# The four modulation lines of an adaLN block in four column tiles of TensorE

### Which function is being tuned?

```python
mod = (silu(c) @ wmod).reshape(B, 6, 1, D)         # c [2, 256], wmod [256, 6 * 256]
sa, ca, ga, sb, cb, gb = (mod[:, n] for n in range(6))
ga = (2 * (ga >= 0) - 1) * maximum(abs(ga), 0.25)  # gb the same
h = layernorm(x) * (1 + ca) + sa                   # x [2, 2048, 256]
x = x + ga * attention(h)                          # 16 heads, keys of 16, values of 64
h = layernorm(x) * (1 + cb) + sb
x = x + gb * ffn(h)                                # fp4-quantized products, 256 -> 704 -> 256
```

### Which lines change?

The stationary of silu(c), two columns wide, is copied sixteen times side by side into a tile of 32 columns (`lines`) by one new VectorE operation early in the preparation. The four lines are then four products of 256 columns, each in a column tile of 32 columns of the array and so in its own 32 partitions of one PSUM quarter. The two lines with the clamp (ga, gb) lie in neighbouring column tiles, so that VectorE clamps both with one set of operations. Only one quarter is taken instead of two, which moves the later uses by one turn, and the store is four DMAs instead of one.

```diff
-        early += [("rows", n) for n in range(2)] if b == 0 else []
+        early += [("rows", 0)] if b == 0 else []
...
+        lines = sb("lines", [P, 2, 16, B])
...
-        mrow = region(v_sb, 12288, 4, D)
+        mrow = region(v_sb, 12288, D)
+        row_order = (0, 3, 1, 2)
...
-                    sp.wait_ge(*rows_made.past(1))
-                    sp.dma_start(rows_d.rearrange("v b d -> b v d"), mrow[0:B, :, :]).then_inc(rows_out.sem, 16)
+                    sp.wait_ge(*rows_made.past(0))
+                    for t, v in enumerate(row_order):
+                        sp.dma_start(rows_d[v], mrow[32 * t:32 * t + B, :]).then_inc(rows_out.sem, 16)
...
             pe.wait_ge(*got_mod2.past(0))
-            for n in range(2):
-                o = take_quarter(0, "rows", n)
-                for k in range(2):
-                    mm = pe.matmul(o[0:B, :], sc4[:, 1, k, :], wm[:, k, 512 + n * 512:1024 + n * 512],
-                                   start=(k == 0), stop=(k == 1))
-                mm.then_inc(rows_mm.sem)
+            pe.wait_ge(*lines_made.past(0))
+            o = take_quarter(0, "rows", 0)
+            for k in range(2):
+                for t, v in enumerate(row_order):
+                    mm = pe.matmul(o[32 * t:32 * t + 32, 0:D], lines[:, k].rearrange("p a b -> p (a b)"),
+                                   wm[:, k, 512 + v * D:512 + (v + 1) * D], start=(k == 0), stop=(k == 1))
+            mm.then_inc(rows_mm.sem)
...
         def mod_rows_dve():
-            for n in range(2):
-                o = quarter_of(0, "rows", n)[0:B]
-                dve.wait_ge(*rows_mm.past(n))
-                if n == 0:
-                    dve.tensor_copy(mrow[0:B, 1, :], o[:, 256:512])
-                    src, gate = o[:, 0:256], mrow[0:B, 0, :]
-                else:
-                    dve.tensor_scalar(mrow[0:B, 2, :], o[:, 0:256], 1.0, None, ALU.add)
-                    src, gate = o[:, 256:512], mrow[0:B, 3, :]
-                sign, size = tmp[0:B, 0, :], tmp[0:B, 1, :]
-                settle(dve.tensor_scalar(sign, src, 0.0, 2.0, ALU.is_ge, ALU.mult))
-                dve.scalar_tensor_tensor(size, sign, -1.0, src, ALU.add, ALU.mult).then_inc(rows_read.sem)
-                dve.wait_ge(*rows_read.past(n))
-                settle(dve.tensor_scalar(size, size, 0.25, None, ALU.max))
-                dve.scalar_tensor_tensor(gate, sign, -1.0, size, ALU.add, ALU.mult).then_inc(rows_made.sem)
-                dve.wait_ge(*rows_made.past(n))
+            o = quarter_of(0, "rows", 0)
+            dve.wait_ge(*rows_mm.past(0))
+            dve.tensor_copy(mrow[64:96, :], o[64:96, 0:D])
+            dve.tensor_scalar(mrow[96:128, :], o[96:128, 0:D], 1.0, None, ALU.add)
+            sign, size, gate, src = tmp[0:64, 0, :], tmp[0:64, 1, :], mrow[0:64, :], o[0:64, 0:D]
+            settle(dve.tensor_scalar(sign, src, 0.0, 2.0, ALU.is_ge, ALU.mult))
+            dve.scalar_tensor_tensor(size, sign, -1.0, src, ALU.add, ALU.mult).then_inc(rows_read.sem)
+            dve.wait_ge(*rows_read.past(0))
+            settle(dve.tensor_scalar(size, size, 0.25, None, ALU.max))
+            dve.scalar_tensor_tensor(gate, sign, -1.0, size, ALU.add, ALU.mult).then_inc(rows_made.sem)
...
             dve.wait_ge(*mod_cols.past(0))
+            dve.tensor_copy(lines[:, :, :, :], sc4[:, 1].unsqueeze(2).to_broadcast([P, 2, 16, B])).then_inc(lines_made.sem)
```

More of the change, by code:

```diff
@@ L251, in adaln_block @@
         got_qkw, got_wv, got_wo = tally("got_qkw", 32), tally("got_wv", 16), tally("got_wo", 16)
-        got_gu, got_wd, rows_out, got_rows = tally("got_gu", 16), tally("got_wd", 32), tally("rows_out", 16), tally("got_rows", 64)
+        got_gu, got_wd, rows_out, got_rows = tally("got_gu", 16), tally("got_wd", 32), tally("rows_out", 64), tally("got_rows", 64)
         got_x = [tally(f"got_x{g}", 16) for g in range(NG)]
@@ L277, in adaln_block @@
         most_made, ratio_made, even_made = tally("most_made"), tally("ratio_made"), tally("even_made")
+        lines_made = tally("lines_made")
         rows_read, rows_made, gu_quant, dn_quant = tally("rows_read"), tally("rows_made"), tally("gu_quant"), tally("dn_quant")
@@ L766, in take_values_act @@
             if b == 0 and i == 4:
-                act.wait_ge(*rows_mm.past(1))
+                act.wait_ge(*rows_mm.past(0))
             if b == 0 and i == 10:
-                act.wait_ge(*rows_made.past(1))
+                act.wait_ge(*rows_made.past(0))
             if b == 0 and i == 12:
```

### What does the profiler show before the change?

How to read it: one execution, slowest core, us unless ns; L and a number is a source line. 1 busy time by engine, 2 the same in 40 slices (tenths; PEclk the granted TensorE clock), 3 DMA queues, 4 the chain that set the end, 5 groups by cost and what they waited for, 6 DMA issues and landing times.

```text
span 1686.1 us, 38834 instructions
## 1 busy us (share of the span) xinstructions
PE 1639.9 (97%) x15446; PEld 814.2 (48%) x15446; DVE 1580.5 (94%) x1708; ACT 1374.2 (82%) x2508; POOL 777.2 (46%) x1625
## 2 busy tenths in 40 slices
PE   8999999999999999999999999999999999999998
PEld 7743233333333333673333333333333379999997
DVE  7899999999999999769999999999999879988887
ACT  5499999999999999669999999999999833333332
POOL 3034445454444445303444544566654457555542
PEclk9999999999999999999999999999999999999999
DMA  6102111112111112511111121111112533534420
GB/s 233 64 8 71 52 50 45 45 45 71 51 51 52 46 45 76 163 43 44 46 46 45 45 69 51 51 52 46 46 45 63 157 114 126 155 125 152 148 67 19
DMA packets 83103, 123.15 MB, mean 73 GB/s; under 512 B 4706, under 2 KB 69098, under 8 KB 82922
## 3 DMA queue, kind: packets, MB, share of 16 engines
q1 hardware_dynamic: 82506, 120.15, 22.4%
q10 hardware_dynamic: 416, 0.53, 0.1%
HBM read 74.52 MB, written 46.15 MB: 72 GB/s over the span
## 4 chain that ended last, share of the span: by engine, by line
DVE 63%; PE 32%; ACT 2%; issue 2%; POOL 1%; DMA 0%; ACTq 0%; POOLq 0%; DVEq 0%
DVE nm L1073 60%; PE acc L443 13%; PE slot L443 10%; PE acc L610 6%; PE slot L666 1%; PE slot L581 1%; DVE ost L1086 1%; ACT e_sb L820 1%; PE slot L464 0%; DMA v_sb<-in_wmod 0%; PE acc L641 0%; DVE qs L1140 0%; DVE e_sb L1128 0%; ACT e_sb L749 0%; DVE e_sb L1147 0%
## 5 line engine op out<-in xcount | busy, mean ns | idle before, releaser
L1073 DVE TENSOR_REDUCE nm<-slot 128x1 f32<-128x1024 f32 x1024 | 1166.1, 1213 | 20.6 <-PE slot L581 18.5
L820 ACT ACTIVATE e_sb<-slot,nm 128x1024 f32<-128x1024 f32 x1024 | 1136.9, 1112 | 17.5 <-DVE nm L1073 12.6
L610 PE MATMUL acc<-e_sb,vp 64*64 64x512 f32 x8192 | 1060.9, 594 | 6.3 <-DVE ost L1086 4.7
L581 PE MATMUL slot<-stq,stk 64*64 64x512 f16 x4096 | 411.5, 388 | 21.6 <-ACT e_sb L820 21.6
L581 PEld LDWEIGHTS slot<-stq,stk 64*64 64x64 f16 x4096 | 117.6, 103 | 625.8 <-ACT e_sb L820 592.1
L610 PEld LDWEIGHTS acc<-e_sb,vp 64*64 64x64 f32 x8192 | 283.3, 132 | 188.6 <-issue 74.0
L1308 POOL TENSOR_TENSOR dlt<-nm 128x4 f32<-128x4 f32 x128 | 25.6, 200 | 412.1 <-DVE nm L1073 412.1
L820 ACT ACTIVATION_READ_ACCUMULATOR e_sb<-slot,nm 128x1 f32 x1024 | 199.8, 195 | 0.0
L1299 POOL TENSOR_TENSOR vp<-v_sb,fac 128x512 f32<-128x512 f32 x128 | 133.4, 1042 | 10.2 <-POOL fac L1289 0.3
L1285 POOL TENSOR_TENSOR rtot<-tot,mone 128x4 f32<-128x4 f32 x128 | 132.7, 1037 | 10.0
L1279 POOL TENSOR_TENSOR wsum<-cor,ssum 128x8 f32<-128x8 f32 x128 | 25.9, 202 | 234.2 <-ACT cor L850 234.2
(11 more groups left out here) (179 smaller groups left out, 1926.8 us busy)
## 6 DMA issues: line engine op xcount, KB each, us to landing
o_r<-o_heads SPq DMA_DIRECT2D x32, 1024.0 KB, 7.5
stk<-qk_parts SPq DMA_DIRECT2D x128, 128.0 KB
o_heads<-ost_hi SPq DMA_DIRECT2D x64, 256.0 KB, 3.4
o_heads<-ost SPq DMA_DIRECT2D x64, 256.0 KB, 4.1
v_sb<-in_x SPq DMA_DIRECT2D x16, 512.0 KB, 6.5
qk_parts<-e_sb SPq DMA_DIRECT2D x32, 256.0 KB, 2.4
stq<-qk_parts SPq DMA_DIRECT2D x128, 64.0 KB
out<-e_sb SPq DMA_DIRECT2D x32, 128.0 KB, 1.8
```

Source lines behind the costliest of these rows:

```text
L581: mm = pe.matmul(slot[s][side * VD:(side + 1) * VD, c * 512:(c + 1) * 512], stk[c * 64:c * 64 + 64, h % 2, i * P + side * VD:i * P + (side ...
L610: mm = pe.matmul(acc[half * VD:(half + 1) * VD, c * 512:(c + 1) * 512], vp[rows, g % 3, gi, half, :], e_v[rows, j % ERING, n0:n0 + 512], s ...
L820: act.activation(e_v[:, j % ERING, half * 1024:(half + 1) * 1024], slot[u % 3][:, :], ACT.Exp, bias=nm[:, g % 4, i, half:half + 1], accum_ ...
L1073: dve.tensor_reduce(nm[:, g % 4, i, half:half + 1], slot[u % 3][:, :], AX.X, ALU.max, negate=True).then_inc(maxed.sem)
```

### How long did it take before?

| what | before |
|---|---|
| median of 3 runs | 1687.57 us (1687.49 to 1687.82) |
| profiled execution, its time and its span | 1687.39 us, span 1686.1 us |
| TensorE busy, VectorE busy, ScalarE busy | 1639.9 us, 1580.5 us, 1374.2 us |
| granted clock of TensorE, mean | 0.998 |
| chain that ended last | VectorE 63%, TensorE 32%, ScalarE 2% |
| lines' four matmuls on TensorE | 3.52 us on the chain |
| two value products beside them | 2.72 us on the chain |

### What happened to the run time?

About level: a run takes 0.15% less time than it did.

| what | before | after |
|---|---|---|
| median of 21 runs each | 1686.99 us (1683.86 to 1690.85) | 1684.27 us (1681.84 to 1687.48) |
| ratio after to before | | 0.9985, 95% interval 0.9979 to 0.9991 |
| profiled execution, span | 1686.1 us | 1684.4 us |

The kernel became faster by 0.15%, which is 2.5 us (1.5 to 3.5).

A forecast was written before the change was run, and what follows sets the result against it. The prediction took TensorE to bound the kernel where the change acts, until about 99 us, then VectorE's maxima. From 1687.57 us it subtracted 2.3 for overlap and added 0.1 for a wait: 1685.4 us, between 1684.5 and 1687.2.

The forecast's parts named there:

- the gain of the overlap: Lines' matmuls on TensorE: sixteen 256-column instructions in four overlapping column tiles take 1.2 us instead of 3.5, saving 2.3 us.
- the wait that it ran into: Third value product after the next waits for VectorE's one read, because a PSUM quarter is saved: perhaps 0.1 us.
- That TensorE sets the pace here, and VectorE doesn't: Preparation until about 99 us: chain unbroken on TensorE; VectorE's quantization ends near 67.8 us, before transposes need it at 70.0.
- The rest unchanged: New copy counted as nothing, nobody waits for the four stores, VectorE's maxima after 101.44 us pass TensorE's saving on whole.
- The sum: Whole kernel: 1687.57 - 2.3 + 0.1 = 1685.4 us, a gain of 0.13%.
- the level that the gain was taken from: Starting time of the whole kernel before the change, taken as 1687.57 us.
- the other open point: Lines on TensorE: the strongest counter-case had full-height column tiles not overlapping, about 4 us, with late stores 1688.5 us.

### Why was the prediction right in its side and too narrow in its range?

The prediction said 1685.4 us, a gain of 2.2 us or 0.13%, between 1684.5 and 1687.2 us, most likely within 0.2% of the kernel before. Measured were 1684.27 us and a gain of 0.15% (2.5 us, interval 1.5 to 3.5). The gain was right in sign and nearly in size; the time lies 0.23 us below the range. Part of the closeness is luck: the gain of the overlap (2.3 us, 2.53 in the trace) and the wait that it ran into (0.1 us, 0.45 measured) were both put too small, and the errors nearly cancelled.

**Main cause of the gain: four column tiles of TensorE work at once.** The prediction reckoned that sixteen instructions of 256 columns, spread over four column tiles, would take 1.2 us instead of 3.5, from the way the attention product overlaps in four tiles of 64 by 64. They took 1.00 us. With all sixteen put into one column tile, each for itself, so that the stored lines were wrong but the work was the same, they took 3.57 us, the stretch from the lines to the first scores went from 17.73 back to 19.79 us (19.77 in the kernel before), and the kernel took 1686.66 us against 1687.28 before, a ratio of 0.9996 (0.9987 to 1.0005). The Trainium skill says in "TensorEngine Tiling (Array Packing)", section Overview, that a dimension of at most 32 allows up to a factor of 4; the factor measured here is 3.57 / 1.00 = 3.6.

**That TensorE sets the pace here, and VectorE doesn't: right for the transposes, wrong at one place.** The prediction held that the quantization of the weights would be ready in time for the transposes. It was, with 2.2 us to spare. With four extra operations of VectorE behind the lines, which gave back the time it had saved, the stretch stayed at 17.73 us, so VectorE's shorter work there is no part of the gain. But the chain that ended last now runs through VectorE's quantization, from 41.14 to 60.83 us, and TensorE waits for it once.

**The wait for VectorE's read of the lines: foreseen, but too small, and put down to the wrong cause.** The prediction put 0.1 us on the wait of a later value product for VectorE's read, as the price of the saved quarter of PSUM. With VectorE's operations on the lines one step earlier the wait vanished, the chain stayed on TensorE, and the stretch fell from 17.73 to 17.28 us, so it costs 0.45 us. TensorE was ready for that product 60.53 - 55.27 = 5.3 us after the lines began (the last instruction of the product before began at 60.30 us, and they follow each other every 0.23 us), but VectorE, which comes to the lines at 3.8 us and then needs four operations of 0.41 to 0.43 us to have read them all, was done at 5.56 us. The rest of the 0.45 us is the slower restart: the first instruction behind the wait took 0.33 us to the next instead of 0.23.

In the kernel before the same product began 62.58 - 54.83 = 7.75 us after the lines, and VectorE had read the second quarter at 6.95 us, 0.80 us ahead. The change brought VectorE's read forward by 1.4 us and TensorE by 2.5 us, and the spare time was gone. So the wait comes from TensorE being ahead, and the saved quarter rather put it off: by the turns, with two quarters one value product fewer would lie between the lines and the first new use of their quarters. No run kept two quarters with the four column tiles, so this last point is read from the code and not measured. The Trainium skill, same page, section PSUM Bottleneck, says that tiling speeds up TensorE but not the reading of its results, which can become the limit. The trace agrees in part: the reading did hold TensorE up for 0.45 us, but mostly because VectorE came to it late, 3.8 us after the lines began; the reading itself took 1.8 us.

**The rest unchanged: right.** The kernel before with the new copy alone (0.20 us, early on VectorE) had a stretch of 19.76 us and a ratio of 0.9999 (0.9990 to 1.0008). From the first scores to the long run of maxima it is 26.77 us in both kernels, so the four stores make nobody wait there; they take SyncE 3.14 us to issue instead of 2.26.

**The sum.** 3.53 - 1.00 = 2.53 us saved, 0.45 waited, 2.08 left; the traces show 19.77 - 17.73 = 2.04, and executions at a mean granted clock of 0.999 differ by 2.1. The prediction had 2.3 - 0.1 = 2.2.

**The step that failed: the level that the gain was taken from.** The prediction subtracted from 1687.57 us, the median of three runs that lay within 0.33 us of each other, and set the lower bound of its range 0.9 us below its forecast as if such runs scattered no more than that. Twenty-one runs of the same kernel spread over 7 us, with a median of 1686.99 us, and single runs of the changed kernel over 5.6 us. The three lie where eight runs of this kernel at a mean granted clock of 0.996 lay when it ran again (1687.48 to 1687.98 us); five at 0.999 took 1685.47 to 1685.64 us. Three runs may agree only because they met the same clock; theirs is not on record.

Of the 1.1 us between forecast and measurement, 0.6 is this level; the other 0.5 is a timed difference (2.7 us between medians) above the forecast 2.2. The interval of the ratio (1.5 to 3.5 us) holds both. When both kernels ran again, 1683.37 to 1683.49 us stood against 1685.47 to 1685.64 at a clock of 0.999, and 1685.58 to 1685.70 against 1687.48 to 1687.98 at 0.996, 2.1 us both times; at 0.997 and 0.998, where the times at one clock are spread over up to 2.3 us, the few runs differ by some 3 us. That makes chance in how the runs fell the likely source of the 0.5 us, but no run proves it. The new copy, the only other change ahead of the lines, is not it: alone it left the time at 1685.02 to 1685.72 us at a clock of 0.999, against 1685.11 to 1685.61.

### What carries over to other kernels?

A few short fp32 products with a narrow stationary can be laid beside each other in column tiles, and the price is read from a neighbouring row that already works in tiles. When one engine gets ahead, work out for the next use of each buffer by how much its reader is ahead now (0.80 us here) and how much of that the change leaves; moving the reader one step earlier cost nothing here. And three runs that agree say little of the level: for a change of 0.1% measure a stretch of the trace that begins at the change, compare executions at the same granted clock too, and give the absolute time the width of the run-to-run scatter.

### What did the runs show of the hardware that had not been expected?

Most of the scatter of the traces goes with TensorE's granted clock, above all in the first 25 us. The columns of this view are the window in us, its length, busy time and instructions of TensorE, weight loads, VectorE, ScalarE and GpSimd, then the granted clock as a share of full speed, the DMA share and GB/s. The kernel after, first trace:

```profile
10.00:13.00 3.00, 3.00 (x16) 3.00 (x16) 2.97 (x10) 1.52 (x3) 0.00 (x0) 0.51 1.09 363
13.00:16.00 3.00, 3.00 (x15) 3.00 (x16) 2.03 (x8) 1.51 (x3) 1.02 (x1) 0.50 1.06 405
16.00:22.00 6.00, 6.00 (x25) 5.14 (x24) 4.58 (x20) 0.79 (x2) 1.77 (x2) 0.64 1.05 371
```

The same code in its second trace:

```profile
10.00:13.00 3.00, 3.00 (x29) 3.00 (x28) 2.94 (x10) 2.25 (x5) 0.00 (x0) 1.00 1.09 364
13.00:16.00 3.00, 2.13 (x15) 1.76 (x14) 2.80 (x10) 0.72 (x2) 1.02 (x1) 1.00 1.06 404
```

The clock stood at half speed (1.2 GHz) from about 10 to 16 us and for part of the time to 22 us in one, and at full speed (2.4 GHz) in the other, with TensorE busy throughout the windows at half speed. From 7 to 10 us it had been busy 2.85 of the 3 us there; over all traces this was 2.39 to 2.85 us where the clock fell and 2.72 to 3.00 us where it didn't, which overlaps. The lines then started at 55.27 us in the first and at 52.97 us in the second. Over all seven traces the start was 52.9 to 53.0 us in the four without such a dip and 54.57 to 55.27 us in the three with one, the kernel before among them. Two traces with an early start of the lines can still differ: in that of the kernel before with the new copy alone a further dip, 0.83 from 1510 to 1520 us, goes with 1.5 us more. What grants or takes the clock is not shown by these runs.

Column tiles of full height, each with its own stream of columns through all 128 rows, were the other open point. They overlap: sixteen instructions took 1.00 us, less than the 1.2 that was estimated.
